# Counting edges by one-hot matmuls: three groups of 128 edges in the fixed part of each window, the rest in the counted loop, instead of four

## What was changed

The number of groups that are always handled outside the loop falls from four to three. With it go the width of the DMA of the fixed groups, the one-hots made for them, the count of matmuls ahead of the loop (`FIXED - 1`, so two a window instead of three, and one behind the loop as before), the start of the loop and the smallest trip bound (`FIXED + 1`, so still at least one pass). Nothing else is edited.

```diff
@@ -36,7 +36,7 @@
 LAST = E - (ROWS - 1) * SPAN
 CELL, PAIRS = 25, N // 25
 WIDTHS = (13, 12)
-FIXED = 4
+FIXED = 3
 KPN = 2 * NG + FIXED
 EXACT = 2048
 HID = 16
```

## The program it belongs to

```python
edge_index = jnp.stack([src, dst])                       # 100000 edges, sorted by dst
h = relu(layernorm(x)); x = x + L0(h, edge_index, ...)   # segment_sum of h[col], self edges dropped, then two dense layers
h = relu(layernorm(x)); x = x + L1(h, edge_index, ...)   # two gcn_conv, norm = dinv[src] * dinv[dst], log_softmax
h = relu(layernorm(x)); x = x + L2(h, edge_index, ...)   # graph attention: leaky_relu, softmax by dst, 4 heads, elu
h = relu(layernorm(x)); x = x + L3(h, edge_index, ...)   # 4 layers of edge attention: softmax by dst, layernorm
...
agg  = jax.ops.segment_sum(gathered, row, num_segments=n)               # L0
out  = jax.ops.segment_sum(h[src] * norm[:, None], dst, num_segments=n) # L1
attn = e / seg_sum[dst]                                                 # L2 and L3
messages = jax.ops.segment_sum(attn[:, None] * V[src], dst, num_segments=n)
```

## The kernel as it stood

| | |
|---|---|
| median of 3 runs | 3004.32 us (3000.54 to 3011.62) |
| profiled execution | 3009.49 us, span 3007.7 us |
| busy over the whole span | PE 84%, VectorE (DVE) 82%, ScalarE (ACT) 65%, GpSimd (POOL) 7% |

### Profiler output for the unedited kernel

One profiled execution on the slowest core, in us unless ns is written; L12 is line 12 of the kernel. 1 busy time (PEld: TensorE's weight loads), 2 busy tenths in 40 slices (PEclk: granted clock), 3 DMA queues, 4 the chain that ended last, 5 costly groups with the idle time before them and its releaser, 6 DMA issues. The chain is left out here.

```text
span 3007.7 us, 59972 instructions
## 1 busy us (share of the span) xinstructions
PE 2511.6 (84%) x19197; PEld 2068.5 (69%) x19197; DVE 2456.1 (82%) x5340; ACT 1962.6 (65%) x3958; POOL 224.6 (7%) x488
## 2 busy tenths in 40 slices
PE   0788888875449888788886599999999999999998
PEld 0555555554447666666664499988998799979997
DVE  7999999953449999899996788877887788868886
ACT  0666666640328888788885477767777677767775
POOL 3000000000000000000000111101110111101110
PEclk9999999987768899899898799999999999999999
DMA  1232332356053233533330243323333234324332
GB/s 43 76 117 107 115 131 92 133 235 164 30 148 109 108 111 121 162 120 112 122 111 27 93 149 133 140 98 130 131 143 137 91 129 149 128 78 143 147 128 86
DMA packets 87376, 355.52 MB, mean 118 GB/s; under 512 B 47453, under 2 KB 59541, under 8 KB 59796
## 3 DMA queue, kind: packets, MB, share of 16 engines
q1 hardware_dynamic: 87149, 352.59, 33.7%
HBM read 285.86 MB, written 65.67 MB: 117 GB/s over the span
## 5 line engine op out<-in xcount | busy, mean ns | idle before, releaser
L1864 ACT ACTIVATE awcol<-aturned 125x500 fp32r<-125x500 f32 (+2 forms) x652 | 373.5, 573 | 310.9 <-PE aturned L1771 307.5
L1961 DVE TENSOR_TENSOR awcol<-aturned,awcol 125x500 fp32r<-125x500 f32 (+2 forms) x652 | 427.7, 656 | 116.4 <-ACT awcol L1864 110.7
L1783 PE MATMUL asum<-awcol,vals_high 125*128 125x512 f32 (+1 forms) x1300 | 477.6, 388 | 0.0
L1366 PE MATMUL gturned<-ident,grow 125*125 125x125 f32 x2500 | 411.2, 306 | 30.1 <-ACT grow L1304 30.1
L1366 PEld LDWEIGHTS gturned<-ident,grow 125*125 125x125 f32 x2500 | 333.7, 205 | 108.5 <-issue 73.1
L1783 PE MATMUL asum<-awcol,vals_low 125*128 125x256 f32 x1300 | 402.8, 319 | 0.0
L1273 DVE SCALAR_TENSOR_TENSOR grow<-line,a_dst 125x3125 f32<-125x3125 f32 x100 | 347.5, 3475 | 38.0 <-DMA line<-lines_dram 25.6
L1304 ACT ACTIVATE grow<-grow,neg 125x3125 f32<-125x3125 f32 x100 | 290.4, 2904 | 125.0 <-DVE neg L1285 125.0
L1282 DVE CUSTOM_DVE_ANT_0 grow<-grow,bias 125x3125 f32<-125x3125 f32 x100 | 341.6, 3416 | 25.7 <-DMA bias<-bias_dram 11.6
L1344 PE MATMUL gparts<-gwcol,h_mem 125*32 125x125 f32 x5000 | 246.1, 292 | 111.4 <-ACT gwcol L1317 111.4
L1317 ACT ACTIVATE gwcol<-gturned 125x1000 f32<-125x1000 f32 x300 | 282.0, 1002 | 16.9 <-PE gturned L1366 16.7
(11 more groups left out here) (305 smaller groups left out, 4874.2 us busy)
## 6 DMA issues: line engine op xcount, KB each, us to landing
abias<-bias_dram SPq DMA_DIRECT2D x100, 1562.5 KB, 6.5
bias<-bias_dram SPq DMA_DIRECT2D x50, 1562.5 KB, 6.5
bias_dram<-lnrow SPq DMA_DIRECT2D x25, 1562.5 KB, 5.2
counts_dram<-pair SPq DMA_DIRECT2D x13, 1562.5 KB, 6.4
pair<-counts_dram SPq DMA_DIRECT2D x13, 1562.5 KB, 16.3
line<-lines_dram SPq DMA_DIRECT2D x8, 1367.2 KB
fixed<-kp SPq DMA_DIRECT2D x250, 4.0 KB, 1.7
agg<-counts_dram SPq DMA_DIRECT2D x2, 1367.2 KB
```

The lines of the kernel that those rows point to most:

```text
L1366: last = pe.transpose(bank[q % RING][:, j // 4, j % 4 * T:(j % 4 + 1) * T], row[n % RING][:, t * T:(t + 1) * T], ident[0:T, 0:T])
L1783: last = pe.matmul(sum_ps[e][:, 0:n_cols], left[:, t, :], buffer[:, j * wide:j * wide + n_cols], start=(t == 0 and n == 0), stop=(t == NT ...
L1864: act.activation(operand(P, e, u, 0), turned(P, e, u), ACT.Copy).then_inc(high_copied, 1)
L1961: dve.tensor_tensor(operand(P, e, u, 1), turned(P, e, u), operand(P, e, u, 0).bitcast(FP32), ALU.subtract).then_inc(low_made, 1)
```

## Timing with the edit

Run time went up by 0.6%.

The change made the kernel slower. The medians are 3028.17 us with it and 3011.41 us before (11 runs each), a ratio of 1.006 with a 95% interval of 1.0045 to 1.0074. (In later sections the kernel before has medians of 3008.32 and 3006.78 us, as it was measured again beside those runs.) The profiled execution after has a span of 3027.2 us, 19.5 us more than before.

A forecast was written before the change was run, and what follows sets the result against it. The prediction took VectorE to bound the counting of edges. It summed -77 us for the smaller fixed part and +62 us for 39 second passes to -15 us, so 2989 us, with a range from 2962 to 3013 us.

The forecast's parts named there:

- what VectorE saves there shortens the kernel nearly in full: Counting of edges: VectorE, busy 94.5 us of 100, bounds it, so its savings shorten the kernel nearly in full.
- work on TensorE is off the path: Counting of edges: TensorE, busy 81.6 us of 100, has fewer matmuls, which were taken to be off the path.
- the first term: VectorE's fixed part: two hot_key operations (0.48 us) and a quarter of hot_place (0.13 us) removed per pair, 77 us over 125.
- the number estimated: Loop over pairs: 39 second passes, estimated from about 3.25 groups in a window of 13 nodes.
- the price: Each second pass: 1.6 us, from VectorE's own 0.77, the single-buffer wait, registers, branch and a TensorE sometimes behind; 62 us in all.

## Afterwards

### Why the prediction was wrong

The forecast was 2989 us, 15 us faster, from a sum of -77 us for the smaller fixed part and +62 us for second passes of the loop. The time came out 17 us slower.

**The main cause.** The smaller fixed part is worth only 44 us on the path, as part of the time that VectorE saves comes back as waiting for TensorE, and the second passes of the loop, which 39 of the 125 pairs now need for their fifth group, cost 59. With three fixed groups and every pair held to one pass the kernel took 2965 us against 3008 before, and its counting ended 43.8 us earlier; with the second passes back, the counting ended 58.6 us later than that. The difference, 14.8 us, is the loss seen in the counting.

**The step that failed: what VectorE saves there shortens the kernel nearly in full.** It was read from one stretch, in which VectorE was busy 94 us of 100 and TensorE 82. But of the 33 us in which VectorE stood idle in the counting, nearly all were waits for TensorE's layer-0 sums: the two engines already met in some of the steps. With the second passes left out VectorE was busy 65 us less and idle 22 us more, and its waits for these sums rose from 33 to 52 us. The sum took 77 us for that term and the path gave back 44. That work on TensorE is off the path failed with it: with half of layer 0's sums left out on TensorE, four fixed groups and the same work on VectorE, the kernel was 15 us faster. With half of the sums left out of both kernels, the gain of three fixed groups in the counting was 53 us in place of 44, from one execution each; the medians don't separate the two gains. How much of the missing 22 us is TensorE's work and how much its clock, which was 0.92 with one pass in every pair and 0.94 before, is not shown.

The Trainium skill (Perfetto Trace Analysis, Identifying the Most-Contended Engine) calls the engine with the highest occupancy the most contended one and says to optimize it first. Here VectorE was that engine, at 94% of the counting, and taking 65 us from it gained 44: work taken from it did pay, but a third of the saving came back as waiting.

**The size of the first term was also too high.** The rows after have 54.7 us less for hot_key and 16.2 less for hot_place, 70.9 together where the sum had 77; and with one pass in every pair the loop's own one-hots took 6 us more than before, which leaves the 65 us.

**What held, in part by luck.** The loop made 39 second passes, the number estimated; that it fits to the pass is luck, for an estimate from mean group counts. They were priced at 1.6 us each, and cost 1.50. Each takes VectorE's own 0.77 us, as forecast. The rest is a balance: the wait for the loop's single buffer was 44.8 / 39 = 1.15 us, where the price left 0.83, and 8 us of idle time for no wait that the profile shows came up before hot_key; in return the waits for the sums fell by 23 us (51.8 with one pass in every pair, 28.8 with second passes), which the price didn't have.

**Why a second buffer gave nothing back.** With two buffers for the loop, the wait there went from 44.8 to 0.9 us, and the kernel was no faster (1.009 against 1.006 of the time before). A VectorE that has waited in the loop finds the sum that it adds next ready, as TensorE multiplies that sum before it uses the next pair's first pass; without the wait in the loop it waits for the sum instead, and these waits rose by 26 us. What was left of the gain, 18 us less waiting for TensorE, went in 16 us of idle time ahead of the second passes that waits for nothing the profile shows, and in 13 us more busy time. How much of that is the price of choosing a buffer by a register isn't shown: with one pass in every pair the same registers cost 6 us and no busy time.

**What stays open.** TensorE's mean clock in the counting fell from 0.94 to 0.90 with the change. In the 39 waits for the loop's buffer the lower clock shows directly only in nine, by 2.5 us in all; what it cost elsewhere, of the 58.6 us, no run told apart. A second buffer without registers, by unrolling the passes, wasn't tried.

### What to carry to other kernels

Before counting a saving on the busiest engine in full, look at what it waits for: where its few idle microseconds are waits for the second engine, part of the saving can come back as more of that wait, here a third. A fixed part that leaves every case a single pass can be worth more than its idle work suggests when the alternative is a counted loop with one buffer: the fixed fourth group cost 0.35 us a pair on the path (43.8 / 125) and a second pass 1.50 us, so by these two figures the smaller fixed part pays only if fewer than about 29 of 125 pairs need the second pass, and 39 did. Before adding a buffer to remove a wait, look where the engine next needs the same producer: the wait may only move there.

### What the runs showed of the hardware

With two buffers for the loop, chosen by a register at run time, and one pass in every pair, the kernel was 0.24% slower (6 us of 3008). With the same edit and 39 second passes, VectorE stood idle 16.4 us in 38 places ahead of them with nothing to wait for that the profile shows, up to 0.8 us; whether for the register or for the loop's branch, no run separates.

In 14 of the 39 second passes with one buffer, the round trip took 0.73 us: 0.05 from the end of VectorE's one-hots until TensorE began, 0.48 for its two bf16 matmuls of 325 and 300 columns, and 0.20 until VectorE began again.
